# Two local-attention layers with a gated MLP: the MLP's first chunk prepared during the last local windows

## The chip, the cores and the metric

One core of one Trainium2 chip. The metric is the time of the whole kernel on the device, in microseconds (us); all times below are in us unless marked ns. The engines are PE (TensorE, with its weight loads as PEld), DVE (VectorE), ACT (ScalarE), POOL (GpSimd) and SP, which here only issues DMAs. Each takes its own instructions in order, and they wait for one another through semaphores.

## What is computed

The input x is 4 x 1024 tokens of width 256, and xn its layer norm. The output is x + attention(xn) + layers(xn): a causal attention with 16 heads of 16, and two layers of another network. What matters here is one of these layers, cut from the reference:

```
def _layer(x, wqkv, qs, ksc, wo, lg, lb, w1, b1, w2, b2):
    h = shift_token(x)                      # second half of the columns from the token before
    q, k, v = jnp.split(h @ wqkv, 3, axis=-1)          # 8 heads of 64
    q, k = rotary_xpos(l2norm(q) * qs, l2norm(k) * ksc)
    o = local_attention(q, k, v)            # window of 128 tokens and the one before
    x = x + o @ wo
    h = shift_token(x)
    h = (h - mu) / jnp.sqrt(var + 1e-05) * lg + lb
    a, g = jnp.split(h @ w1 + b1, 2, axis=-1)          # 682 each
    return x + (a * jax.nn.gelu(g, approximate=False)) @ w2 + b2
```

## The kernel before

Three programs run one after the other: `project`, `attend` and `local_layers`. Only the last is touched. For each of its two layers l it walks 32 **windows** of 128 tokens (i from 0 to 15, j in 0, 1; window number 2i + j), and then 8 **chunks** of 512 tokens for the MLP (i from 0 to 3, j in 0, 1). All order is written out by hand: each engine has its own list of calls, and every dependence is a semaphore. A matrix product of full precision is made of three products of two rounded parts, HI and LO: ACT or DVE writes HI as a rounded copy, DVE or POOL then subtracts it to get LO (`weights_hi_parts` and `split_weights` for weights; `outputs_hi` and `outputs_lo` for the heads' outputs; `split_input` and `input_lo` for the MLP's input).

**A window** is worked on over several steps. `step(l, i, j)` on PE turns keys and queries of its window (`turn_side`), projects its values, weights the values of the window before (`weighted`), makes the scores, projects keys of the window two ahead, makes the output product of the window before (`project_out`), and turns the normalised probabilities (`turn_prob`). On DVE the same step has the outputs' LO part of the window before (`outputs_lo`, L1690), eight masked maxima (L1674), the scaling of the probabilities (L1684), the residual sum of the window before (`add_residual`, L1699, which signals `y_ready`), and the rotation and norms of the window two ahead (L1656 to L1644). ACT keeps keys and queries (L1485, L1490), copies outputs (L1522) and values, and does the exponentials. POOL adds up the rotated parts (L1085) and raises norms to the power of -1/2 (L1087, L1092). SP stores each finished window to `layer_mid` in DRAM as `y_ready` allows, and loads residuals.

**A chunk** is loaded back from `layer_mid` (`load_f`, L1170 and L1171, 512 KB into `fin[j]` for the input and `load_fres` for the residual). DVE makes the statistics (`deviation`, L1726 to L1732), POOL the power of the variance (`inverse_deviation`, L1097), DVE normalises (`layer_norm`, L1738), PE turns the eight 128 x 128 blocks (`turn_f`, L1377), ACT applies gain and bias (`affine_tiles`, L1551), DVE casts (`split_input`, L1746), POOL subtracts (`input_lo`, L1103). Then `hidden_tiles` makes twelve hidden products (six tiles k of g, five of a), ACT the gelu, DVE the product of both, and `project_hidden` the output. For every chunk but the first of a layer, this preparation is done inside the chunk before. In layer 1 each chunk also turns and adds the output of the causal attention (`attn_in`, L1385).

**The seam** between window 31 and chunk (0, 0) of each layer: SP waits until all windows are stored, then loads. On DVE `split_weights` (L1627) for w1 and w2, `deviation`, `layer_norm` and `split_input` stand behind the last `add_residual`. PE waits for the weights' parts and turns, and then makes the hidden products. ACT's rounded copies of w1 and w2 (L1590) stand in front of step (15, 1).

The buffers of windows and chunks share one arena, `plain`: both start at offset 0, so a chunk's `fin[0]` lies over the windows' inputs. `ps_ft` is the same PSUM memory as `ps_s[0]`, which the windows use for scores.

## Time and profile before

| | |
|---|---|
| time, median of 3 runs (lowest, highest) | 1956.94 (1953.04, 1960.67) |
| the profiled execution's own time | 1951.6 |
| its span, first to last instruction | 1949.8 |
| busy: PE / DVE / ACT / POOL | 1767.2 (91%) / 1456.5 (75%) / 1172.3 (60%) / 817.0 (42%) |
| mean granted clock of PE | 0.957 |

The span is one execution; time outside it is its start and end. Busy shares are means over stages with different limits. `project` and `attend` take about the first 590; layer 0's windows follow until 1027, its chunks until about 1260; layer 1's windows end at about 1697. The two seams are at 1027 to 1043 and at 1696 to 1712.

### The profile page before, as it was taken

To read this page: it belongs to the slowest core of one execution; us is meant where nothing else is said; L and a number is where in the kernel's file an instruction comes from. 1 tells how busy PE (TensorE), PEld (TensorE's weight loads), DVE (VectorE), ACT (ScalarE), POOL (GpSimd) and SP (SyncE) were. 2 spreads that over 40 slices of the span, in tenths; PEclk is the share of its full clock that TensorE was granted. 3 is DMA by queue.
4 is the path that set the end of the run, shared out by engine and by line. 5 is a ranking of instruction groups with operands and counts; after the bars stand their busy time and mean duration, and the time that the engine had idled before them with its cause. 6 is when DMAs were issued, how large, how long until landed. Compare 5 with 4: busy or idle time off the path is not lost.

```text
span 1949.8 us, 42498 instructions
## 1 busy us (share of the span) xinstructions
PE 1767.2 (91%) x14144; PEld 1355.8 (70%) x14144; DVE 1456.5 (75%) x4480; ACT 1172.3 (60%) x2748; POOL 817.0 (42%) x863
## 2 busy tenths in 40 slices
PE   6668999999966999999996999689999999689998
PEld 5554544444525888888875888678888888578888
DVE  6349999999926889888874555378888888655653
ACT  3225888888864777777772333257777777533332
POOL 1002333333324555555533544255555555245554
PEclk9877999999987999999997999889999999989999
DMA  4652222333212111011103221121110110132330
GB/s 163 227 216 78 62 67 74 78 78 78 63 54 74 34 34 34 28 31 34 31 20 100 66 65 54 36 69 34 34 32 27 34 34 29 55 103 65 97 98 33
DMA packets 120927, 127.84 MB, mean 66 GB/s; under 512 B 13588, under 2 KB 104488, under 8 KB 120632
## 3 DMA queue, kind: packets, MB, share of 16 engines
...
q14 instruction: 76, 0.62, 0.1%
...
## 4 chain that ended last, share of the span: by engine, by line
PE 33%; DVE 18%; POOL 12%; issue 3%; ACT 2%; DMA 1%; DVEq 0%; SPq 0%; POOLq 0%; ACTq 0%
PE l_ps_s L1423 6%; PE l_ps_k L404 6%; DVE plain L1684 4%; PE l_ps_h L404 4%; PE l_ps_o L404 4%; POOL plain L1087 3%; POOL plain L1092 3%; PE l_ps_q L404 3%; POOL plain L1085 3%; DVE plain L1738 3%; DVE plain L1674 2%; DVE plain L1656 2%; DVE plain L1660 2%; PE l_ps_s L1312 2%; PE l_ps_o L1335 2%
## 5 line engine op out<-in xcount | busy, mean ns | idle before, releaser
L814 ACT ACTIVATE prob<-ps_t 128x512 f32<-128x512 f32 x576 | 313.3, 598 | 61.6 <-PE ps_t L738 56.4
L1085 POOL TENSOR_TENSOR plain<-plain 128x512 f32<-128x512 f32 x128 | 164.6, 1286 | 401.7 <-DVE plain L1660 391.2
L1505 ACT ACTIVATE plain<-plain 128x256 f32<-128x256 f32 x512 | 253.6, 498 | 69.3 <-DVE plain L1674 68.9
L875 DVE CUSTOM_DVE_ANT_0 ps_s<-ps_s,causal 128x512 f32<-128x512 f32 (+3 forms) x512 | 234.7, 520 | 4.2 <-PE ps_s L699 1.0
L404 PE MATMUL l_ps_k<-wqkv_s,rounded 128*128 128x512 f32 x768 | 217.1, 419 | 10.6 <-DVE rounded L1632 10.4
L596 POOL TENSOR_SCALAR_AFFINE_SELECT prob<-prob 128x256 f32<-128x256 f32 x256 | 99.8, 408 | 276.5 <-ACT prob L814 276.5
L764 PE MATMUL ps_o<-prob,vs 128*32 128x256 f32 (+1 forms) x2816 | 185.5, 352 | 2.9 <-POOL prob L596 0.9
L404 PEld LDWEIGHTS l_ps_k<-wqkv_s,rounded 128*128 128x128 f32 x768 | 137.3, 192 | 60.4 <-issue 19.9
L881 DVE TENSOR_REDUCE minus_far<-ps_s 128x1 f32<-128x512 f32 x256 | 161.8, 683 | 18.5 <-PE ps_s L699 15.3
L1684 DVE TENSOR_SCALAR plain<-plain 128x256 f32<-128x256 f32 x512 | 157.9, 351 | 9.1
L738 PE MATMUL ps_t<-qs,ks 50*128 50x512 f32 (+3 forms) x768 | 145.6, 416 | 6.2 <-ACT prob L814 4.6
L699 PE MATMUL ps_s<-ks,qs 48*128 48x512 f32 (+3 forms) x768 | 131.6, 381 | 20.7 <-PEq L160 11.1
L1323 PE MATMUL l_ps_s<-ident,plain 128*128 128x128 f32 x1024 | 140.1, 280 | 10.2 <-DVE plain L1684 9.4
L1423 PE MATMUL l_ps_s<-w_s,rounded 128*128 128x256 f32 x1088 | 142.9, 286 | 5.2 <-POOL rounded L1111 5.2
L1515 ACT ACTIVATE plain<-l_ps_s 128x512 f32<-128x512 f32 x256 | 140.5, 607 | 6.6 <-PE l_ps_s L1323 1.7
L1323 PEld LDWEIGHTS l_ps_s<-ident,plain 128*128 128x128 f32 x1024 | 115.9, 142 | 36.1 <-DVE plain L1684 27.8
L1423 PEld LDWEIGHTS l_ps_s<-w_s,rounded 128*128 128x128 f32 x1088 | 134.2, 190 | 9.6 <-POOL rounded L1111 7.0
L738 PEld LDWEIGHTS ps_t<-qs,ks 50*128 50x128 f32 x768 | 65.1, 186 | 108.2 <-ACT prob L814 102.6
L1111 POOL TENSOR_TENSOR rounded<-plain,rounded 128x512 fp32r<-128x512 f32 x80 | 103.9, 1299 | 71.2 <-ACT rounded L1559 71.2
L1312 PE MATMUL l_ps_s<-plain 64*128 64x256 f32 x1024 | 127.9, 389 | 2.0 <-ACT plain L1485 2.0
L1335 PEld LDWEIGHTS l_ps_o<-plain,l_values 128*64 128x64 f32 x2048 | 110.7, 137 | 22.9 <-issue 22.9
L1335 PE MATMUL l_ps_o<-plain,l_values 128*64 128x128 f32 x2048 | 126.2, 276 | 0.0
...
## 6 DMA issues: line engine op xcount, KB each, us to landing
...
plain<-layer_in SPq DMA_DIRECT2D x128, 64.0 KB, 1.9
...
```

Source lines behind the costliest of these rows:

```text
L404: mm = pe.matmul(out, stationary(a, f), moving(b, f), start=n == 0, stop=n == len(steps) - 1)
L738: mm = pe.matmul(ps_t[:, bank_of("tile", n, h), at:at + cols], ks[j][r, kt * P:(kt + 1) * P], qs[j][r, lo:lo + cols], start=True, stop=True)
L764: mm = pe.matmul(ps_o[g * VW:(g + 1) * VW, place * P:(place + len(tiles)) * P], vs[j][:, h, kt, :], held, start=(kt, a) == (0, 0), stop=(k ...
L814: act.activation(buffer_of(j, n)[:, h], ps_t[:, bank_of("tile", n, h)], ACT.Exp).then_inc(p_ready, 1)
L875: ins = dve.tensor_tensor_reduce(made, made, causal[:, CHUNK - n:CHUNK], -1.0, -NEG, ALU.add, ALU.min, minus_max[half][:, h, t:t + 1])
L1085: pool.tensor_tensor(side(unit, s), straight[:, s], crossed[:, s], ALU.add).then_inc(added, 1)
L1312: mm = pe.matmul(score_half(p, h2), queries[r, p, :], keys[r, p].rearrange("d s n -> d (s n)"), start=True, stop=True)
L1323: mm = pe.transpose(turned_bank(p)[:, (2 * h2 + s) * P:(2 * h2 + s + 1) * P], prob[p][:, h2, s * P:(s + 1) * P], ident[:])
L1335: mm = pe.matmul(ps_o[h2 * DL:(h2 + 1) * DL, p * P:(p + 1) * P], values[:, s, 2 * p + h2, :], prob_t[p][:, h2, s, :], start=s == 0, stop=s ...
L1423: mm = pe.matmul(where, hid[:, a, f, rows], w2_s[:, b, f, :], start=f == 0 and n == 0 and not final, stop=f == FT and n == 1)
L1505: ins = act.activation(prob[p][:, h2, :], prob[p][:, h2, :], ACT.Exp, bias=minus_max[:, h:h + 1], scale=-1.0, accum_out=row_sum[:, h:h + 1])
L1684: ins = dve.tensor_scalar(prob[p][:, h2, :], prob[p][:, h2, :], row_inv[:, h:h + 1], None, ALU.mult)
```

## The change

On SP the load of chunk (0, 0)'s input is issued after the store of window 27 instead of after that of window 31; so is the first load of `attn_in` in layer 1. `fin[0]`, `attn_in` and the small statistics get memory behind that of the windows, so `plain` grows from 11344 to 13432 words a partition; the other chunk buffers are arranged so that `affine` lies over memory that the last windows no longer use, and in the other arena `ft` and `hid` change places. The first chunk's turned blocks go to `ps_q` and `ps_k` instead of `ps_ft` (`turned_f`). `deviation` is done after step (14, 0), `layer_norm` after step (14, 1), `turn_f` inside step (15, 1), `affine_tiles` and `split_input` after it and ahead of the last window's outputs. ACT's copy of w1 comes before step (15, 0), that of w2 before step (15, 1); DVE's subtractions come after each. The input of chunk (0, 1) and both residuals are still loaded after the last store.

```
             return part.rearrange(f"p ({' '.join(names)}) -> p {' '.join(names)}", **dict(zip(names, shape)))
...
-    plain, rounded = Arena("plain", F32, 11344), Arena("rounded", F32R, 8192)
+    plain, rounded = Arena("plain", F32, 13432), Arena("rounded", F32R, 8192)
     wqkv_s = tensor(ctx, "wqkv_s", [P, 2, KE, 3 * INNER], F32R)
...
     heads = rounded.take(2, PAIRS, P)
...
-    plain.at = rounded.at = 0
-    fin = [plain.take(CT, E) for _ in range(2)]
-    fres = [plain.take(CT, E) for _ in range(2)]
-    fout = [plain.take(CT, E) for _ in range(2)]
-    affine = plain.take(KE, CHUNK)
-    gate = [plain.take(CHUNK) for _ in range(2)]
-    hidden = [plain.take(CHUNK) for _ in range(2)]
+    fin_first, attn_in = plain.take(CT, E), plain.take(CT, E)
     stats, mean_var = plain.take(CT, 6), plain.take(CT, 2)
     var_eps, rstd = plain.take(CT), plain.take(CT)
-    attn_in, x_in = plain.take(CT, E), plain.take(CT, E)
+    beyond = plain.at
+    plain.at = rounded.at = 0
+    gate = [plain.take(CHUNK)]
+    fin = [fin_first, plain.take(CT, E)]
+    fres = [plain.take(CT, E)]
+    affine = plain.take(KE, CHUNK)
+    gate.append(plain.take(CHUNK))
+    fres.append(plain.take(CT, E))
+    fout = [plain.take(CT, E) for _ in range(2)]
+    hidden = [plain.take(CHUNK) for _ in range(2)]
+    x_in = plain.take(CT, E)
+    assert plain.at <= beyond - 2 * CT * E
     attn_t = wo_s[:].rearrange("p s k n -> p (s k n)").rearrange("p (s k n) -> p s k n", s=2, k=KE)
+    hid = rounded.take(2, HT, CHUNK)
     ft = rounded.take(2, KE, CHUNK)
-    hid = rounded.take(2, HT, CHUNK)
...
     ps_h = psum(ctx, "l_ps_h", [P, CHUNK])
...
     def away(i, j, n):
...
         return i + (j + n) // 2, (j + n) % 2
+
+    def turned_f(i, j, f):
+
+        return (ps_q, ps_k)[f] if is_first(i, j) else ps_ft[:, f, :]
...
     def score_half(p, h2):
...
...
                         window(l, i, j)
-                inverse_deviation(l, 0, 0)
+                        if (i, j) == (WI - 1, 0):
+                            inverse_deviation(l, 0, 0)
                 input_lo(l, 0, 0)
...
                 for j in range(2):
+                    sp.wait_ge(mid_out[j], 16 * (WI * l + WI - 3))
+                load_f(l, 0, 0)
+                if last:
+                    load_attn(0)
+                for j in range(2):
                     window(l, WI - 2, j, load_next=False)
...
                     sp.wait_ge(mid_out[j], 16 * WI * (l + 1))
+                load_f(l, 0, 1)
                 for j in range(2):
-                    load_f(l, 0, j)
                     load_fres(l, 0, j)
                 if last:
-                    load_attn(0)
                     load_x(0, 0)
...
                          PAIRS).then_inc(y_made, 1)
...
-            def step(l, i, j, before=True, next2=True, next3=True):
+            def step(l, i, j, before=True, next2=True, next3=True, mlp=False):
                 turn_side(l, i, j, 1)
...
                     project_side(l, *away(i, j, 2), 0)
+                if mlp:
+                    pe.wait_ge(v_kept, WINDOWS * (l + 1))
+                    turn_f(l, 0, 0)
                 for p in range(PAIRS):
...
                     for q in range(CT):
-                        mm = pe.transpose(ps_ft[:, f, q * P:(q + 1) * P], fin[j][:, q, f * P:(f + 1) * P], ident[:])
+                        mm = pe.transpose(turned_f(i, j, f)[:, q * P:(q + 1) * P], fin[j][:, q, f * P:(f + 1) * P], ident[:])
                     mm.then_inc(f_turned, 1)
...
             def turn_attn(i, j):
...
             def hidden_tiles(l, i, j):
                 t = CHUNKS * l + 2 * i + j
+                if is_first(i, j):
+                    pe.wait_ge(y_ready, WINDOWS * (l + 1))
+                    pe.wait_ge(weights_split, 4 * l + 3)
                 pe.wait_ge(f_lo, KE * (t + 1))
...
                 final = l == DEPTH - 1
+                if is_first(i, j):
+                    pe.wait_ge(weights_split, 4 * l + 4)
                 if final:
...
                 step(l, WI - 1, 0, next2=False, next3=False)
-                step(l, WI - 1, 1, next2=False, next3=False)
+                step(l, WI - 1, 1, next2=False, next3=False, mlp=True)
                 for p in range(PAIRS):
...
                 project_out(l, WI - 1, 1)
-                pe.wait_ge(weights_split, 4 * l + 4)
-                turn_f(l, 0, 0)
                 for j in range(2):
...
                         act.wait_ge(f_lo, KE * t)
-                    act.activation(affine[:, f, :], ps_ft[:, f, :], ACT.Identity, bias=gb[:, 1, f:f + 1],
+                    act.activation(affine[:, f, :], turned_f(i, j, f)[:, :], ACT.Identity, bias=gb[:, 1, f:f + 1],
                                    scale=gb[:, 0, f:f + 1]).then_inc(f_affine, 1)
...
             def hidden_hi(t, k, first):
...
                     affine_tiles(l, i + j, 1 - j)
...
-            def weights_hi_parts(parts):
-                at = 0
+            def weights_hi_parts(parts, at=0):
                 for dst, k, cols in parts:
...
                         step(l, i, j)
+                act.wait_ge(weights_in, (QKV_IN + MLP_IN) * (l + 1))
+                weights_hi_parts(((w1_s, KE, W1C),))
                 step(l, WI - 1, 0, next2=False)
-                act.wait_ge(weights_in, (QKV_IN + MLP_IN) * (l + 1))
-                weights_hi_parts(((w1_s, KE, W1C), (w2_s, HT, E)))
+                weights_hi_parts(((w2_s, HT, E),), KE * W1C)
                 step(l, WI - 1, 1, next2=False)
+                affine_tiles(l, 0, 0)
                 outputs_hi(l, WI - 1, 1)
-                affine_tiles(l, 0, 0)
                 for j in range(2):
...
...
         @block.vector
         def _(dve):
-            def split_weights(l, base, parts):
-
-                at = 0
+            def split_weights(l, base, parts, at=0):
+
                 for n, (dst, k, cols) in enumerate(parts):
...
                         step(l, i, j)
-                for j in range(2):
-                    step(l, WI - 1, j, next2=False)
+                        if (i, j) == (WI - 2, 0):
+                            deviation(l, 0, 0)
+                layer_norm(l, 0, 0)
+                step(l, WI - 1, 0, next2=False)
+                dve.wait_ge(weights_in, (QKV_IN + MLP_IN) * (l + 1))
+                split_weights(l, 2, ((w1_s, KE, W1C),))
+                step(l, WI - 1, 1, next2=False)
+                split_weights(l, 3, ((w2_s, HT, E),), KE * W1C)
+                split_input(l, 0, 0)
                 outputs_lo(l, WI - 1, 1)
                 add_residual(l, WI - 1, 1)
-                dve.wait_ge(weights_in, (QKV_IN + MLP_IN) * (l + 1))
-                split_weights(l, 2, ((w1_s, KE, W1C), (w2_s, HT, E)))
-                deviation(l, 0, 0)
-                layer_norm(l, 0, 0)
-                split_input(l, 0, 0)
                 for j in range(2):
...
```

**DVE, between step (14, 0) and step (14, 1)**, before. The first four rows end the rotation of window 30; L1632 is the LO part of window 31's input, and L1690 that of window 28's outputs.

```order
L1656 TENSOR_TENSOR plain<-l_ps_q,rotary 128x512 [waits l_added,l_sq_ready]
L1660 TENSOR_TENSOR plain<-l_ps_q,rotary 128x8x32 x2
L1641 TENSOR_REDUCE l_norm2<-plain 128x8 [waits l_q_inverted,l_sq_ready]
L1644 TENSOR_REDUCE plain<-l_norm2 128x16 [waits l_norm_sum]
L1632 TENSOR_TENSOR rounded<-l_ps_h,rounded 128x256 [waits l_h_hi]
L1690 TENSOR_TENSOR rounded<-l_ps_o,rounded 128x512 [waits l_o_hi]
```

After, at the same place (L1745 to L1751 are the statistics of the chunk, L1651 and L1709 the former L1632 and L1690):

```order
L1675 TENSOR_TENSOR plain<-l_ps_q,rotary 128x512 [waits l_added,l_sq_ready]
L1679 TENSOR_TENSOR plain<-l_ps_q,rotary 128x8x32 x2
L1660 TENSOR_REDUCE l_norm2<-plain 128x8 [waits l_q_inverted,l_sq_ready]
L1663 TENSOR_REDUCE plain<-l_norm2 128x16 [waits l_norm_sum]
L1745 BN_STATS plain<-plain 128x6 [waits l_f_in0]
L1745 BN_STATS plain<-plain 128x6 x3
L1749 BN_AGGR plain<-plain 128x2 [waits l_f_stats]
L1749 BN_AGGR plain<-plain 128x2 x3
L1751 TENSOR_SCALAR plain<-plain 128x4 [waits l_f_aggr]
L1651 TENSOR_TENSOR rounded<-l_ps_h,rounded 128x256 [waits l_h_hi]
L1709 TENSOR_TENSOR rounded<-l_ps_o,rounded 128x512 [waits l_o_hi]
```

Five rows of statistics, with a wait for the chunk's load, stand ahead of the two subtractions.

**DVE, from window 30's last residual sum on**, before; L1627 are the weights' LO parts, L1726 to L1732 the statistics and L1738 the normalisation:

```order
L1699 TENSOR_TENSOR plain<-l_ps_h,plain 128x256 [waits l_mid_out0,l_res_in0,l_y_made]
L1690 TENSOR_TENSOR rounded<-l_ps_o,rounded 128x512 [waits l_o_hi]
L1699 TENSOR_TENSOR plain<-l_ps_h,plain 128x256 [waits l_mid_out1,l_res_in1,l_y_made]
L1627 TENSOR_TENSOR w1_s<-lw_raw,w1_s 128x2816 [waits l_weights_hi,l_weights_in]
L1627 TENSOR_TENSOR w2_s<-lw_raw,w2_s 128x1536 [waits l_weights_hi]
L1726 BN_STATS plain<-plain 128x6 [waits l_f_in0]
L1726 BN_STATS plain<-plain 128x6 x3
L1730 BN_AGGR plain<-plain 128x2 [waits l_f_stats]
L1730 BN_AGGR plain<-plain 128x2 x3
L1732 TENSOR_SCALAR plain<-plain 128x4 [waits l_f_aggr]
L1738 TENSOR_SCALAR plain<-plain 128x256 [waits l_f_rstd]
L1738 TENSOR_SCALAR plain<-plain 128x256 x3
```

After, where only w2's part and the casts (L1765) are left, ahead of window 31's outputs (L1709) and residual sum (L1718):

```order
L1718 TENSOR_TENSOR plain<-l_ps_h,plain 128x256 [waits l_mid_out0,l_res_in0,l_y_made]
L1646 TENSOR_TENSOR w2_s<-lw_raw,w2_s 128x1536 [waits l_weights_hi]
L1765 CAST rounded<-plain 128x512 [waits l_f_affine] x2
L1709 TENSOR_TENSOR rounded<-l_ps_o,rounded 128x512 [waits l_o_hi]
L1718 TENSOR_TENSOR plain<-l_ps_h,plain 128x256 [waits l_mid_out1,l_res_in1,l_y_made]
L1782 SCALAR_TENSOR_TENSOR plain<-l_ps_k,b1_t,plain 128x512 [waits l_gate_ready,l_a_made]
```

The residual sum of window 31 is now followed by the first hidden tile (L1782).

**PE, the output product of window 30**, before (L1323 turns the probabilities of window 31):

```order
L404 MATMUL l_ps_h<-wo_s,rounded 128x256 [waits l_y_ready,l_o_lo]
L404 MATMUL l_ps_h<-wo_s,rounded 128x256 x11
L1323 MATMUL l_ps_s0<-ident,plain 128x128 [waits l_max_ready,l_p_ready]
L1323 MATMUL l_ps_s0<-ident,plain 128x128 x3
L1323 MATMUL l_ps_s0<-ident,plain 128x128 [waits l_max_ready,l_p_ready]
```

After, with the eight blocks of the chunk (L1394) in between:

```order
L404 MATMUL l_ps_h<-wo_s,rounded 128x256 [waits l_y_ready,l_o_lo]
L404 MATMUL l_ps_h<-wo_s,rounded 128x256 x11
L1394 MATMUL l_ps_q<-ident,plain 128x128 [waits l_f_norm,l_v_kept]
L1394 MATMUL l_ps_q<-ident,plain 128x128 x3
L1394 MATMUL l_ps_k<-ident,plain 128x128 x4
L1337 MATMUL l_ps_s0<-ident,plain 128x128 [waits l_max_ready,l_p_ready]
```

The blocks wait for the normalisation and for the kept values, and the probabilities stand behind them.

## Rows read from the trace of the kernel before

**Rows 1.** The chain that ended last, layer 0's seam; columns: start, length, what.
```profile
1043.41 2.93 PE l_ps_h L404 x6
...
1051.91 1.36 PE l_ps_h L404 x6
```

**Rows 2.** PE's timeline, layer 0; start, length, line, operation, count, [idle before <- releaser].
```profile
1012.61 2.00 PE L1312 MATMUL l_ps_s<-plain 64*128 64x256 f32 x16 [0.68 <-ACT plain L1485]
...
1038.02 1.94 PE L1377 MATMUL l_ps_s<-ident,plain 128*128 128x128 f32 x8 [11.18 <-DVE plain L1738]
...
1060.79 1.66 PE L404 MATMUL l_ps_o<-rounded,w_s 128*128 128x512 f32 x6 [0.72 <-DVE plain L1763]
```

**Rows 3.** PE's timeline, layer 1's last windows, seam and first chunk.
```profile
1682.89 2.00 PE L1312 MATMUL l_ps_s<-plain 64*128 64x256 f32 x16 [1.36 <-ACT plain L1485]
...
1706.91 1.94 PE L1377 MATMUL l_ps_s<-ident,plain 128*128 128x128 f32 x8 [10.74 <-DVE plain L1738]
1712.31 1.97 PE L1385 MATMUL l_ps_s<-ident,plain 128*128 128x128 f32 x8 [3.45 <-POOL rounded L1103]
...
1730.61 1.68 PE L404 MATMUL l_ps_o<-rounded,w_s 128*128 128x512 f32 x6 [0.72 <-DVE plain L1763]
```

**Rows 4.** Windows view: stretch, length, busy PE PEld DVE ACT POOL, clock, DMA share, GB/s.
```profile
1006.00:1008.00 2.00, 2.00 (x12) 2.00 (x11) 0.12 (x1) 1.47 (x3) 0.00 (x0) 0.50 0.38 111
...
1655.00:1673.00 18.00, 17.63 (x156) 14.58 (x152) 14.88 (x56) 11.87 (x35) 11.87 (x9) 1.00 0.05 15
...
1712.30:1719.00 6.70, 6.70 (x21) 5.64 (x22) 1.38 (x2) 3.16 (x4) 0.00 (x0) 0.55 0.26 78
```

**Rows 5.** DVE's timeline, layer 1, from step (14, 1) to the chunk.
```profile
1657.05 0.69 DVE L1690 TENSOR_TENSOR rounded<-l_ps_o,rounded 128x512 fp32r<-128x512 f32 x1 [1.29 <-ACT rounded L1522]
...
1669.83 0.69 DVE L1690 TENSOR_TENSOR rounded<-l_ps_o,rounded 128x512 fp32r<-128x512 f32 x1 [1.62 <-ACT rounded L1522]
...
1683.31 0.69 DVE L1690 TENSOR_TENSOR rounded<-l_ps_o,rounded 128x512 fp32r<-128x512 f32 x1 [6.32 <-ACT rounded L1522]
...
1696.55 4.75 DVE L1627 TENSOR_TENSOR w_s<-lw_raw,w_s 128x2816 fp32r<-128x2816 f32 x2
1702.12 1.40 DVE L1726 BATCH_NORM_STATS2 plain<-plain 128x6 f32<-128x256 f32 x4 [0.81 <-DMA plain<-layer_mid]
...
1705.38 1.38 DVE L1738 TENSOR_SCALAR plain<-plain 128x256 f32<-128x256 f32 x4 [1.12 <-POOL plain L1097]
1708.85 0.43 DVE L1746 CAST rounded<-plain 128x512 fp32r<-128x512 f32 x1 [2.08 <-ACT plain L1551]
1709.70 1.21 DVE L1746 CAST rounded<-plain 128x512 fp32r<-128x512 f32 x1 [0.42 <-ACT plain L1551]
```

**Rows 6.** Source view of line 1590, copies of w1 and w2: ns min/median/max.
```profile
L1590 ACT ACTIVATE w_s<-lw_raw x4: 1465/2013/2553, 1007.6 to 1680.4; 128x2816 fp32r<-128x2816 f32 x2, 128x1536 fp32r<-128x1536 f32 x2
```

**Rows 7.** SP's timeline, layer 1: window 27's store, second half of fin[0]'s load.
```profile
1651.53 0.32 SPq L1165 DMA_DIRECT2D layer_mid<-plain  x1
...
1698.83 0.51 SPq L1171 DMA_DIRECT2D plain<-layer_mid  x1
```

**Rows 8.** POOL's timeline, layer 1: second sum of window 31.
```profile
1667.48 1.27 POOL L1085 TENSOR_TENSOR plain<-plain 128x512 f32<-128x512 f32 x1 [0.56 <-DVE plain L1660]
```

**Rows 9.** ACT's timeline, layer 1: output copies of windows 29 and 31, affine tiles.
```profile
1669.20 0.60 ACT L1522 ACTIVATE rounded<-l_ps_o 128x512 fp32r<-128x512 f32 x1 [2.48 <-PE l_ps_o L1335]
...
1693.10 0.60 ACT L1522 ACTIVATE rounded<-l_ps_o 128x512 fp32r<-128x512 f32 x1 [1.31 <-PE l_ps_o L1335]
1708.04 1.63 ACT L1551 ACTIVATE plain<-l_ps_s,gb 128x512 f32<-128x512 f32 x2 [14.34 <-PE l_ps_s L1377]
```

**Rows 10.** Timeline: a power beside two scalings, layer 0; a normalisation in a chunk.
```profile
618.26 1.64 POOL L1092 TENSOR_TENSOR plain<-plain,l_minus_half 128x8 f32<-128x8 f32 x1
...
618.53 0.62 DVE L1684 TENSOR_SCALAR plain<-plain 128x256 f32<-128x256 f32 x2
...
1725.15 4.74 DVE L1738 TENSOR_SCALAR plain<-plain 128x256 f32<-128x256 f32 x4
```

## Prediction

> **What bounds it now.** The page gives PE 91% of the span, so I looked for places where PE stands still, and the change speaks of one: the seam between a layer's last local window and its MLP. First the chain that ended last, then each engine's timeline around both seams, and the windows view for the clock. In layer 0 PE ends the last window's output products at 1026.84 (1038.02 less 11.18 of idle), turns the first MLP chunk in 1.94, waits again, and starts the first hidden product at 1043.41 [rows 1, 2]. In layer 1 it ends the products at 1706.91 - 10.74 = 1696.17 and starts its MLP work at 1712.31, after a second idle of 3.45 [rows 3]. So 16.57 us lie between local work and MLP in layer 0 and 16.14 in layer 1, and everything in them is a chain: store, load, weights split, statistics, power, normalisation, turning, affine, cast, subtraction. The reader is to see one PE row with two digits of idle in each layer. The granted clock is the second effect: the stretch after the seam of layer 1 has 0.55, that is mostly the lower of two levels, while the steady windows have 1.00 with PE busy 17.63 of 18.00 [rows 4]. Six products that take 1.36 at full clock took 2.93 there [rows 1].
>
> **The change, step by step.** I date all steps by layer 1 and name layer 0 where it differs.
>
> (a) The stretch between products and MLP goes. What stays between them is the last residual sum: DVE goes on 0.38 after PE's products end (1696.55 against 1696.17) [rows 3, 5]; I leave 0.45 for it and the start. Gain 16.57 - 0.45 = 16.1 in layer 0, 16.14 - 0.45 = 15.7 in layer 1. This needs all the rest to be ready by then, which (b) to (e) check.
>
> (b) ScalarE's first copy of w1 moves from before the last window's keys to before those of the window ahead. Today PE waits 0.68 (layer 0) and 1.36 (layer 1) for those keys [rows 2, 3], since 2.55 + 1.47 of copying stand before them [rows 6]. With 1.47 alone ScalarE is back in time: gain 0.68 and 1.36.
>
> (c) The statistics come between the last two pairs of windows on DVE, ahead of two instructions on which PE waits. DVE now idles 1.29 before the output subtraction of 1657.05 [rows 5], that is from 1655.76, after some 0.4 for the last input's subtraction, ahead of which the statistics are put: it is free for them at 1655.4. The load is issued behind the store of 1651.53 and a residual load; at some 0.4 for each issue the second half goes at 1652.8. In the seam the second half was issued at 1698.83 and the statistics started at 1702.12, so landing takes 3.3 [rows 5, 7]. By that it lands at 1656.1, 0.7 after DVE is free. The statistics ran from 1702.12 to 1704.26 (1705.38 less 1.12) [rows 5], 2.1, so they end near 1658.2, then come 0.4 of the last input's subtraction and the output subtraction at 1658.5 instead of 1657.05. Behind it stand all maxima of that window, PE's turning of the probabilities waits for these, and PE has nothing to spare there (17.63 of 18.00). Loss 1.5. If the load were there at once, 0.9; if DVE's work hid it wholly, 0. POOL's power of the deviation, 1 us, falls into its idle time.
>
> (d) The normalisation takes the idle 1.62 before 1669.83 [rows 5]: 1.38 alone. When it starts, POOL is in its second sum of a window, which ended 1668.75 against DVE's free time of 1668.21 [rows 5, 8], so up to 0.5 more, together 1.7 to 1.9. ScalarE has 2.55 of w1 copying before the keys; it idles 2.48 there, right behind the queries [rows 9], so PE may wait some 0.1 to 0.2. I take 0.15 beyond (c). Bounds 0 and, if each of four operations waits for a POOL operation, 4.74 - 1.38 = 3.4 [rows 5, 10]; I take the low side for the reason under the rivals. DVE's subtraction for w1 is the larger part of 4.75 for both (2816 of 4352 columns: 3.1) and goes into an idle of 6.32 [rows 5]; uncovered it would cost 3.1. That for w2 (1.7) goes where DVE waits for the last output copy.
>
> (e) At the end ScalarE does two affine operations, 1.63, between turned probabilities and the last output copy, where it idles 1.31 [rows 9]: 0.2. DVE casts both tiles ahead of the last output subtraction, and POOL starts on the first as soon as it is cast: the second cast then took 1.21 instead of 0.43 [rows 5]. In the seam this cost the same, but now the output subtraction, the products and the residual stand behind it. I take 0.8 for both; without collision 0.1. The eight transposes on PE (half of their 1.94, so 1.0 at full clock [rows 3]) stand where PE must wait for DVE's first normalised probabilities, which come after six maxima: nothing, and 1.0 if that cover were gone.
>
> (f) The clock. If PE has no long rest, the first ten groups of hidden products take 10 x 1.36 = 13.6. Today they take 1060.79 - 0.72 - 1043.41 = 16.7 in layer 0, and with the attention's transposes 1730.61 - 0.72 - 1712.31 = 17.6 in layer 1 against some 14.4 [rows 1, 2, 3]. Gain 3.1 each, of which a part is given back: the second chunk's load still waits for the last store, and lands 5.5 after the sum (1696.6 to 1702.12) [rows 5]. Its statistics are then late for the DVE, which must multiply the second and third tile (0.7 each) and normalise (4.74 beside POOL [rows 10]) before the fourth tile: 5.5 + 2.1, not before the third tile's products at 8.2, + 0.7 + 4.74 (up to 5.9 if POOL is caught earlier) + 0.7 = 14.4 to 15.5, where PE would be ready at 13.6. So 1.3 is given back in layer 0, 0.7 in layer 1, whose transposes of the attention give 0.8 more. Gain 1.8 and 2.4. Below: nothing, if the clock falls anyhow.
>
> Sum: layer 0: 16.1 + 0.7 - 1.5 - 0.15 - 0.8 + 1.8 = 16.1. Layer 1: 15.7 + 1.4 - 1.5 - 0.15 - 0.8 + 2.4 = 17.0. Together 33. The profiled execution took 1951.6 (span 1949.8 and 1.8 around it), which gives 1918.5; it lies 5.3 under the median of the runs shown, 1956.9, which gives 1924. I predict the median.
>
> **Rivals.**
> 1. The clock falls anyhow. In layer 0 it stood at 0.50 for 1006 to 1008, in the middle of local work with waits of about a microsecond only [rows 4]; the new seam keeps two rests of one to two microseconds. Then (f) is nothing, -29, and a further fall in the local steps costs 1 to 2 more: 1928 to 1930. Layer 1 shows no such fall before its seam.
> 2. The normalisation waits for POOL each time. In a chunk four operations took 4.74 beside POOL's sums, against 1.38 alone [rows 5, 10]. In the new place the next four POOL operations follow each other closely, two of them powers. That is the mechanism; the price is 3.1 to 3.4 in each layer, all behind the output subtraction: -33 + 6.5 = -26.5, 1930. Against it: two scalings of probabilities on DVE, the same operation on the same shape, took 0.62 together inside a power of POOL that ran from 618.26 to 619.90 [rows 10]; powers don't hold DVE up. The Trainium skill, page SBUF — State Buffer, section SBUF: two separate sides, says that GpSimd or a two-port VectorE operation gets the shared ports for the whole instruction, and the other blocks. By that rule the rival would be the forecast, 1930; the cast of 1.21 agrees with it, the 0.62 inside a power does not.
> 3. Slower. DVE takes its instructions in order, and the wait for the load stands ahead of the whole of window 29's work. PE stands with it. Each microsecond of landing beyond 3.3 costs one, twice in the kernel. The gain is used up at about 16.5 more, a landing of 20; at 25 it is 1956.9 - 33 + 2 x 21.7 = 1967. Against it: the same load landed in 3.3 while the queue had more in it, and in the local stretch DMA had a share of 0.05 [rows 4].
> 4. It doesn't do what it says: the MLP's start waits for something else that is late, as a weight split or the residual sum's store. The products' start names the subtraction of the input, the w1 split and the residual sum; by (c) to (e) the last is the latest by 2 us. If another took its place by the whole seam the time would be 1957.
>
> **How the numbers follow.** Forecast 0.60 (own range 1918 to 1930), rival 1 0.22, rival 2 0.12, rival 3 0.02, rival 4 0.02, and 0.02 for nothing measurable by several small losses. The best case, with statistics hidden and layer 0's local clock falls gone too, is -38: 1919; the three runs before spread over 7.6, and a median shifts by some microseconds for that alone. Range 1916 to 1933. A measurement of this kernel tells about 0.5%, 10 us, from nothing; all of the forecast and of rivals 1 and 2 lie beyond it: faster 0.94, same 0.04, slower 0.02.
>
> **What would show it.** On PE's timeline the two digits of idle are gone, and the first hidden product stands within 1 us of the last residual sum; eight transposes stand ahead of the last window's turned probabilities. On DVE: a wait for the load of 0.7 before the statistics (c), four normalising operations in 1.4 to 1.9 (d; 4.7 for rival 2), a second cast of 1.2 (e), a wait of about 1 for the second chunk's load. The first hidden groups take 1.4 to 1.5 each (f), not 2.7 as now. I am wrong if the statistics' wait is longer than 3 us, or if the clock column shows 0.5 from the last local window into the MLP.

## The result: 1.0 to 1.4% faster, 2 us beyond the range at first

| | us |
|---|---|
| kernel before, first comparison, 4 runs | 1956.01 (1953.04 to 1960.67) |
| changed kernel, first comparison, 4 runs | 1935.2 (1924.43 to 1942.88) |
| ratio, 95% interval | 0.9898 [0.9857, 0.9939] |
| changed kernel, two later comparisons | 1927.5 and 1929.27; ratios 0.9857 [0.9814, 0.99] and 0.9878 [0.9844, 0.9912] |
| changed kernel, median of all 16 runs | 1929.3 (1919.43 to 1942.88) |

The prediction was 1924 (1916 to 1933). Its mechanism is there in both layers, but it is worth some 28 to 29 us, not 33. The rest of the first median arises ahead of the changed code; the runs below show most of it to be scatter. The profiled execution took 1934.66 with a span of 1932.8 (before 1951.6 and 1949.8), and PE is now busy for 92% of it.

Two fixed points serve to read the traces. W is the issue of window 27's store on SP, the last landmark ahead of all that the change moved. K is the time from W to PE's eleventh and last group of hidden products in the first chunk. (The kernel makes eleven groups, two for each of five tiles and one for the sixth, and not twelve.) This group has 0.72 of idle in front of it and ends [rows 2] and [rows 3]. SP's timeline after, start and length first:

```profile
992.79 0.32 SPq L1175 DMA_DIRECT2D layer_mid<-plain  x1
...
1649.06 0.32 SPq L1175 DMA_DIRECT2D layer_mid<-plain  x1
...
1650.39 0.51 SPq L1181 DMA_DIRECT2D plain<-layer_mid  x1
1650.94 0.51 SPq L1187 DMA_DIRECT2D plain<-attn_out  x1
```

From W of layer 0 to W of layer 1 the profile before has 1651.53 [rows 7] - 980.66 = 670.9, the one after 656.3; from there to the span's end 298.3 and 283.7. That is 14.6 and 14.5, 29.1 together. But the first W came at 992.8 instead of 980.7: 12.1 were lost in code that nobody had touched, and only 16.9 showed in the time of the profiled execution.

PE's timeline after, layer 0's last windows and seam (answers [rows 2]):

```profile
1028.05 1.71 PE L404 MATMUL l_ps_h<-wo_s,rounded 128*128 128x256 f32 x12
1029.59 0.60 PE L1394 MATMUL l_ps_q<-ident,plain 128*128 128x128 f32 x4
...
1038.45 1.69 PE L404 MATMUL l_ps_h<-wo_s,rounded 128*128 128x256 f32 x12 [2.15 <-DVE rounded L1709]
1040.66 2.93 PE L404 MATMUL l_ps_h<-rounded,w_s 128*128 128x512 f32 x6 [0.52 <-DVE plain L1718]
1043.39 2.76 PE L404 MATMUL l_ps_k<-rounded,w_s 128*128 128x512 f32 x6
1045.95 1.97 PE L404 MATMUL l_ps_o<-rounded,w_s 128*128 128x512 f32 x6
...
1058.18 1.66 PE L404 MATMUL l_ps_o<-rounded,w_s 128*128 128x512 f32 x6 [0.72 <-DVE plain L1782]
```

And layer 1 (answers [rows 3]):

```profile
1657.80 1.65 PE L404 MATMUL l_ps_k<-wqkv_s,rounded 128*128 128x512 f32 x6 [1.97 <-DVE rounded L1651]
...
1682.05 2.00 PE L1326 MATMUL l_ps_s<-plain 64*128 64x256 f32 x16
...
1694.39 2.15 PE L404 MATMUL l_ps_h<-wo_s,rounded 128*128 128x256 f32 x12 [2.15 <-DVE rounded L1709]
1697.05 1.92 PE L1402 MATMUL l_ps_s<-ident,plain 128*128 128x128 f32 x8 [0.52 <-DVE plain L1718]
1698.67 1.67 PE L404 MATMUL l_ps_h<-rounded,w_s 128*128 128x512 f32 x6
...
1713.31 1.66 PE L404 MATMUL l_ps_o<-rounded,w_s 128*128 128x512 f32 x6 [0.73 <-DVE plain L1782]
```

The idle of over ten us is gone; 0.52 for the residual sum remains, and the wait for the last keys (0.68 and 1.36) has vanished. Two things are worse than before: a wait of 1.97 at 1657.80, and one of 2.15 ahead of the last output products. A third is no better: in layer 0 the first hidden products take 2.93 and 2.76, still at half clock. DVE's timeline after has the causes of the two waits (answers [rows 5]), with a POOL row beside it (answers [rows 8, 10]):

```profile
997.46 1.41 DVE L1745 BATCH_NORM_STATS2 plain<-plain 128x6 f32<-128x256 f32 x4 [0.78 <-DMA plain<-layer_mid]
...
1011.35 1.74 DVE L1757 TENSOR_SCALAR plain<-plain 128x256 f32<-128x256 f32 x4
...
1655.27 1.41 DVE L1745 BATCH_NORM_STATS2 plain<-plain 128x6 f32<-128x256 f32 x4 [2.32 <-DMA plain<-layer_mid]
...
1668.73 1.76 DVE L1757 TENSOR_SCALAR plain<-plain 128x256 f32<-128x256 f32 x4
...
1677.51 3.08 DVE L1646 TENSOR_TENSOR w_s<-lw_raw,w_s 128x2816 fp32r<-128x2816 f32 x1
1682.80 0.69 DVE L1709 TENSOR_TENSOR rounded<-l_ps_o,rounded 128x512 fp32r<-128x512 f32 x1 [2.20 <-ACT rounded L1542]
...
1692.35 1.38 DVE L1765 CAST rounded<-plain 128x512 fp32r<-128x512 f32 x1 [0.24 <-ACT plain L1571]
```

```profile
1010.70 1.28 POOL L1094 TENSOR_TENSOR plain<-plain 128x512 f32<-128x512 f32 x1 [0.55 <-DVE plain L1679]
1011.93 1.69 POOL L1096 TENSOR_TENSOR plain<-plain,l_minus_half 128x8 f32<-128x8 f32 x1
```

ScalarE has the affine tiles ahead of the last output copy (answers [rows 9]); the copies of w1 and w2 still take 2.55 and 1.48 ([rows 6]).

```profile
1690.87 0.78 ACT L1571 ACTIVATE plain<-l_ps_q,gb 128x512 f32<-128x512 f32 x1
1691.54 0.78 ACT L1571 ACTIVATE plain<-l_ps_k,gb 128x512 f32<-128x512 f32 x1
1692.29 0.60 ACT L1542 ACTIVATE rounded<-l_ps_o 128x512 fp32r<-128x512 f32 x1
```

The windows view after (stretch, length, busy PE, PEld, DVE, ACT, POOL, granted clock, DMA share, GB/s; answers [rows 4]):

```profile
130.00:210.00 80.00, 61.81 (x388) 29.09 (x388) 56.50 (x184) 27.93 (x57) 11.12 (x28) 0.54 0.24 78
...
1038.00:1041.00 3.00, 2.03 (x13) 1.83 (x14) 0.82 (x2) 0.25 (x1) 1.16 (x1) 0.84 0.00 0
1041.00:1047.00 6.00, 6.00 (x15) 4.65 (x15) 0.81 (x2) 0.69 (x1) 0.00 (x0) 0.51 0.60 173
1697.00:1704.00 7.00, 6.95 (x31) 6.08 (x32) 3.54 (x7) 4.06 (x6) 0.00 (x0) 0.87 0.56 162
1650.00:1656.00 6.00, 5.83 (x59) 4.50 (x57) 3.65 (x10) 2.94 (x7) 4.93 (x4) 1.00 0.74 215
```

Between 1041 and 1047 PE works all the time, at 0.51. In layer 1 the same stretch has 0.87. The first row is a stretch in the causal attention, where the 12.1 went. The chain that ended last (answers [rows 1]) passes, as it did before, through DVE's normalisation of the second chunk (3.31 at 1056.76 before):

```profile
1040.66 2.93 PE l_ps_h L404 x6
...
1054.15 3.32 DVE plain L1757 x3
```

### The profile page after: what moved, and what is told of

Same layout as the page of the kernel before. It is cut to its first block, busy times and chain, and to the rows that moved or that the text cites. A ratio compares the mean times of both kernels' runs of the same rounds, so it can differ in the third digit from the quotient of the medians.

```text
span 1932.8 us, 42504 instructions
## 1 busy us (share of the span) xinstructions
PE 1777.7 (92%) x14144; PEld 1356.9 (70%) x14144; DVE 1457.4 (75%) x4480; ACT 1171.6 (61%) x2748; POOL 816.7 (42%) x863
## 4 chain that ended last, share of the span: by engine, by line
PE 40%; DVE 15%; POOL 9%; issue 2%; ACT 2%; DMA 1%; DVEq 0%; SPq 0%; POOLq 0%; ACTq 0%
PE l_ps_k L404 8%; PE l_ps_s L1445 6%; PE l_ps_h L404 5%; PE l_ps_q L404 4%; PE l_ps_o L404 4%; PE l_ps_s L1326 3%; PE l_ps_o L1349 3%; DVE plain L1703 3%; PE l_ps_s L1337 3%; DVE plain L1757 2%; POOL plain L1096 2%; POOL plain L1101 2%; DVE plain L1693 2%; DVE plain L1679 2%; POOL plain L1094 2%
## 5 line engine op out<-in xcount | busy, mean ns | idle before, releaser
L764 PE MATMUL ps_o<-prob,vs 128*32 128x256 f32 (+1 forms) x2816 | 191.6, 362 | 2.7 <-POOL prob L596 0.9
L404 PEld LDWEIGHTS l_ps_k<-wqkv_s,rounded 128*128 128x128 f32 x768 | 137.1, 192 | 63.3 <-issue 19.2
L738 PE MATMUL ps_t<-qs,ks 50*128 50x512 f32 (+3 forms) x768 | 149.6, 427 | 6.0 <-ACT prob L814 4.5
```

The lines of the kernel that those rows point to most:

```text
L404: mm = pe.matmul(out, stationary(a, f), moving(b, f), start=n == 0, stop=n == len(steps) - 1)
L738: mm = pe.matmul(ps_t[:, bank_of("tile", n, h), at:at + cols], ks[j][r, kt * P:(kt + 1) * P], qs[j][r, lo:lo + cols], start=True, stop=True)
L764: mm = pe.matmul(ps_o[g * VW:(g + 1) * VW, place * P:(place + len(tiles)) * P], vs[j][:, h, kt, :], held, start=(kt, a) == (0, 0), stop=(k ...
```

## The experiments

All profiles in one table; "clock" is the granted clock of 130 to 210, in the attention, which no kernel here changes. Each of e3 to e10 ran once.

| kernel | us | W, layer 0 | K, layer 0 / 1 | W to W | W to end | clock |
|---|---|---|---|---|---|---|
| before | 1951.6 | 980.7 | 80.1 / 79.1 | 670.9 | 298.3 | 0.74 |
| e2 before again | 1952.2 | 983.7 | 77.9 / 78.5 | 669.2 | 297.4 | 0.70 |
| e3 weights only | 1942.5 | 975.1 | 78.4 / 77.5 | 669.1 | 296.4 | 0.76 |
| changed | 1934.7 | 992.8 | 65.4 / 64.3 | 656.3 | 283.7 | 0.54 |
| e1 changed again | 1933.6 | 990.9 | 65.3 / 65.4 | 655.9 | 285.0 | 0.57 |
| e12 changed, third | 1929.0 | 989.6 | 63.9 / 64.1 | 654.0 | 283.7 | 0.60 |
| e4 weights late | 1942.5 | 992.4 | 69.0 / 69.0 | 659.8 | 288.5 | 0.55 |
| e5 attention load later | 1922.1 | 979.8 | 63.9 / 65.5 | 655.5 | 285.0 | 0.72 |
| e6 load early | 1925.3 | 987.8 | 62.6 / 63.3 | 652.9 | 282.8 | 0.62 |
| e7 cast last | 1926.0 | 986.4 | 63.0 / 63.5 | 654.8 | 283.0 | 0.60 |
| e8 fill | 1919.1 | 977.0 | 63.3 / 64.0 | 655.3 | 284.8 | 0.77 |
| e9 fill, second load early | 1925.8 | 988.3 | 62.5 / 63.2 | 653.0 | 282.7 | 0.62 |
| e10 second load early | 1922.2 | 981.0 | 65.2 / 64.1 | 655.8 | 283.5 | 0.70 |
| e11 all together | 1911.8 | 980.9 | 59.8 / 59.4 | 650.2 | 279.0 | 0.70 |

**Both kernels again (e1, e2).** No edit.

> The changed kernel once more. In the two profiles the stretch that the change touches, from the issue of window 27's store to the first product of the chunk's sixth hidden tile, fell from 80.1 and 79.1 us to 65.4 and 64.3 (layers 0 and 1), 29.6 together, but the whole span only by 17.0: window 27 of layer 0 came 12.1 later, after code that the change does not touch. Theory A (chance): that shift is the moment at which PE's clock comes back to its upper level after the start of the causal attention (about 165 us in the profile of before, about 205 in that of the changed kernel), it varies from execution to execution in both kernels, and over ten executions the difference of the medians comes near 29: a ratio of 0.985. The stretches are again 65.4 and 64.3 within 0.7. Theory B (the change does it, for instance through where its memory or its instructions lie): the start of the local windows is 8 to 12 later in every execution of the changed kernel, and the ratio stays at 0.989 to 0.990.

> The kernel before, as one of the kernels compared. Theory A: its time against itself differs by several us from run to run, its clock comes back at a moment that is not 165 us again, and the start of the local windows moves with that moment alone. Theory B: its local windows start at the same time as in the first profile, within 2 us.

Medians 1927.5 (1919.43 to 1939.7, ratio 0.9857) and 1953.15 (ratio 0.9992 [0.9967, 1.0017]). K came back at 65.3 / 65.4 and 77.9 / 78.5, within 2.3 of the first profiles. The kernel before alone ran from 1943.92 to 1966.6 in 17 runs of this comparison, so a median of three or four runs can lie several microseconds off.

K scatters too. In layer 0 the unchanged code gave 65.4 and 65.3 in two profiles and 63.9 in two others (e12, and e5, whose edit is in layer 1 only). The first two have a stretch of about 4 us at a clock of 0.50 that begins 26 to 28 after W, among the last windows, and the others have none. In layer 1 the changed kernel's profiles with and without such a stretch have 65.4 against 64.3 and 64.1. So 1.2 to 1.5 of a difference in K can be this alone, and the edits below are read against profiles that agree in it.

**Weights alone, and all but the weights (e3, e4).** The first is the kernel before with the splits in the gaps, the second the changed kernel without that:

```
+                act.wait_ge(weights_in, (QKV_IN + MLP_IN) * (l + 1))
+                weights_hi_parts(((w1_s, KE, W1C),))
                 step(l, WI - 1, 0, next2=False)
-                act.wait_ge(weights_in, (QKV_IN + MLP_IN) * (l + 1))
-                weights_hi_parts(((w1_s, KE, W1C), (w2_s, HT, E)))
+                weights_hi_parts(((w2_s, HT, E),), KE * W1C)
```

(ScalarE, from e3; DVE's `split_weights` in the same way. e4 moves both back behind step (15, 0) and behind the last residual sum.)

> The kernel before with one part of the change alone: both weights are split in the gaps, on ACT and DVE, and the chunk is still loaded and prepared after the last window. My account: in the seam of before, DVE's split (4.75) ran beside store and load, and DVE still idled 0.8 for the load, so this part is worth no more than PE's wait for the last window's keys, 0.7 in layer 0 and 1.4 in layer 1, and the stretch is 79.4 and 77.7. Rival: the split stands on the path, and the stretch falls by 4 to 5 in each layer.

> The changed kernel with both weights split where they were before: ACT ahead of step (15, 1), DVE after the last residual sum. My account: with the load hidden nothing covers DVE's split any more; the first hidden product waits 3.1 for w1, ACT's copy costs 0.7 and 1.4 again ahead of the last keys, and the product of the hidden parts needs w2 much later. The stretch is 65.4 + 3.8 = 69.2 and 64.3 + 4.5 = 68.8, and PE's first groups run at half clock in both layers, which adds up to 2 in layer 1. Rival: the split is hidden here as well, and the stretch grows by 1 to 1.5 only.

The weights alone leave the seam as it was, and K is 78.4 / 77.5 for 79.4 and 77.7 expected. PE's timeline of e3:

```profile
1030.71 1.94 PE L1377 MATMUL l_ps_s<-ident,plain 128*128 128x128 f32 x8 [11.15 <-DVE plain L1737]
1036.09 2.93 PE L404 MATMUL l_ps_h<-rounded,w_s 128*128 128x512 f32 x6 [3.44 <-POOL rounded L1103]
```

An idle of 11.15, although 4.75 of splitting had been taken out of the chain in front of it. DVE's timeline of e3 has the reason:

```profile
1025.56 1.41 DVE L1725 BATCH_NORM_STATS2 plain<-plain 128x6 f32<-128x256 f32 x4 [5.55 <-DMA plain<-layer_mid]
```

The load, for which DVE had waited 0.81 [rows 5], is now waited for 5.55: the split had only covered it. In e4, with the chunk prepared and the weights late, 4.4 of the gain in each layer are missing (W to W 659.8 for a mean of 655.4, W to end 288.5 for 284.1), and K is 69.0 in both layers, as expected. PE waits 3.56 ahead of its first hidden products where 0.52 was left:

```profile
1043.97 2.90 PE L404 MATMUL l_ps_h<-rounded,w_s 128*128 128x512 f32 x6 [3.56 <-issue]
```

So in W to W the weights are worth 0.9 alone, the rest of the change 10.2 alone, and both 14.6 together: the splits pay only once the chunk is prepared.

**The attention's load later, the chunk's load earlier (e5, e6).**

```
...
                 load_f(l, 0, 0)
-                if last:
-                    load_attn(0)
                 for j in range(2):
                     window(l, WI - 2, j, load_next=False)
+                if last:
+                    load_attn(0)
```

e6 has this and issues `load_f(l, 0, 0)` two windows earlier, behind window 25's store.

> The changed kernel, but layer 1's first load of the attention's output is issued behind the stores of windows 28 and 29 instead of right behind the chunk's load. Before the statistics DVE waited 0.78 in layer 0, where the load is alone, and 2.32 in layer 1, where it has this one behind it. Theory: the second load takes DMA time from the first. Then the wait in layer 1 falls to 0.8, the load lands 3.3 after its second half was issued instead of 4.9, and the stretch from window 27's store to the sixth hidden tile (64.3 in the first profile, 65.4 in the second) falls by 1.5 in layer 1 and stays 65.4 in layer 0. Rival: layer 1's load is slower for its own reasons; then nothing moves.

> As the one before, and the chunk's load issued two windows earlier, behind window 25's store. Theory: DVE's wait for it is gone in both layers, and the statistics alone remain, 2.1 against DVE's idle of 1.3. PE's wait for the last input's subtraction (0.86 and 1.97) goes to 0 to 0.2. The stretch falls by 0.8 in layer 0 and by 0.8 more in layer 1: 64.6 and 62.0 to 63. Rival: PE has slack there after all and the wait was free; then the stretch stays.

DVE's timeline of e5, layer 1, and of e6:

```profile
1641.47 0.76 DVE L1745 BATCH_NORM_STATS2 plain<-plain 128x6 f32<-128x256 f32 x2 [2.26 <-DMA plain<-layer_mid]
```

```profile
991.63 1.39 DVE L1745 BATCH_NORM_STATS2 plain<-plain 128x6 f32<-128x256 f32 x4
...
1644.55 1.40 DVE L1745 BATCH_NORM_STATS2 plain<-plain 128x6 f32<-128x256 f32 x4
```

My theory that the 512 KB behind the load slow it down in layer 1 fell: with them gone the wait is 2.26, as it was. The early load takes both waits away. K falls to 62.6 / 63.3; against the profiles with the same clock in the last windows that is 1.3 in layer 0 and 2.1 in layer 1.

With the load's place unchanged, DVE waited 1.27 to 2.50 for it in layer 1 (nine profiles) and 0.61 to 1.04 in layer 0. No run changes what makes layer 1 later, but the packets of the DMA queues point at something. The DMA view of e5, 1635.5 to 1643 in 40 slices, has GB/s and the one packet that is not of SP's queue:

```profile
GB/s 0 0 0 164 344 191 6 71 186 355 175 90 128 309 350 339 341 415 328 243 137 25 3 11 8 11 11 22 22 0 0 0 0 0 0 0 0 0 0 0
...
q8 instruction: 1, 0.02, 0.9%
```

That packet holds 16 KB of instructions; it starts 3.4 after W, in the midst of the load, and takes 1.03. Most of the load is over by 1639.5, but some packets trickle at 3 to 22 GB/s until about 1641. In layer 0 no such packet starts before the load has landed (7.0 to 8.8 after W). Of the nine profiles, eight have the packet at 3.1 to 3.4 after W in layer 1 and waits of 1.97 to 2.50; e8 has it at 1.3, just as the load's second half is issued, and a wait of 1.27. So the instruction packet among the load's is the likely cause, not shown by a run that moves it.

**The second cast behind the output subtraction (e7).**

```
...
-                split_input(l, 0, 0)
+                split_input(l, 0, 0, (0,))
                 outputs_lo(l, WI - 1, 1)
+                split_input(l, 0, 0, (1,))
```

> The changed kernel with DVE's second cast moved behind the last output subtraction. In the changed kernel it took 1.38 instead of 0.43 with POOL's subtraction beside it, and PE waited 2.15 for the output subtraction where it waited 1.43 before. Theory: that wait is the cast's, and goes back to 1.4; the stretch falls by 0.7 in each layer (64.7 and 63.6), and the cast, now behind POOL's first subtraction, takes 0.43. Rival: ACT's output copy is what is late; then PE's wait stays over 2.

**Twelve transposes ahead of the last output products (e8).** They write to free PSUM what nobody reads, and fill PE's rest:

```
+                for n in range(12):
+                    pe.transpose(ps_s[1][:, 1, n % 4 * P:(n % 4 + 1) * P], fin[0][:, 0, 0:P], ident[:])
                 project_out(l, WI - 1, 1)
```

> The changed kernel with twelve transposes more on PE between the last weighting and the last output product, whose result nobody uses. In layer 0 both profiles of the changed kernel have PE's first hidden groups at half clock (2.93, 2.76 and 1.8 to 2.0), though PE rests only 2.15 and 0.52 before them. Theory: these rests let the clock fall. Filled for 1.6 of the 2.15 the first groups take 1.4 to 1.6 each in both layers, and the stretch of layer 0 falls by 1.5 to 2.5, to 63 to 64. Rival: the clock falls for what PE did earlier (it also fell in step (15, 0) at 1020), or the filling comes too late; then the first groups take 2.9 again and the stretch stays.

PE's timeline of e7, layer 0, then its DVE, then PE of e8:

```profile
1031.09 1.70 PE L404 MATMUL l_ps_h<-wo_s,rounded 128*128 128x256 f32 x12 [1.42 <-DVE rounded L1709]
1033.30 1.66 PE L404 MATMUL l_ps_h<-rounded,w_s 128*128 128x512 f32 x6 [0.52 <-DVE plain L1718]
1034.80 1.53 PE L404 MATMUL l_ps_k<-rounded,w_s 128*128 128x512 f32 x6
```

```profile
1030.95 0.42 DVE L1765 CAST rounded<-plain 128x512 fp32r<-128x512 f32 x1
...
1038.82 1.41 DVE L1745 BATCH_NORM_STATS2 plain<-plain 128x6 f32<-128x256 f32 x4 [1.71 <-DMA plain<-layer_mid]
```

```profile
1032.54 1.66 PE L404 MATMUL l_ps_o<-rounded,w_s 128*128 128x512 f32 x6 [0.60 <-DVE plain L1784]
...
1040.29 1.78 PE L404 MATMUL l_ps_o<-rounded,w_s 128*128 128x512 f32 x6 [2.02 <-DVE plain L1784]
```

Both keep the clock: the first groups take 1.66 and 1.5 instead of 2.93 and 2.76. The cast took 0.42, not 1.38, since POOL's subtraction of the first tile is over when it starts, and the wait fell from 2.15 to 1.42. K of e7 is 63.0 / 63.5, which against the profiles with the same clock in the last windows is 2.3 and 1.9 less, for 0.7 expected: the moved cast and the clock together. But from the first product to the eleventh group e8 still took 1040.29 - 1023.49 = 16.8, against 17.5 in the changed kernel, and its K of 63.3 / 64.0 is only 0.7 and 0.2 under the profiles that, like it, have no fall in the last windows. The clock's gain comes back as a wait for the second chunk's load (1.71 in e7, 2.38 in e8).

**The second chunk's load early (e9, e10).** `fin[1]` gets memory of its own too, and is loaded ahead of the last two windows' stores; e9 has the transposes beside it, e10 has not.

```
...
-    plain, rounded = Arena("plain", F32, 13432), Arena("rounded", F32R, 8192)
+    plain, rounded = Arena("plain", F32, 14456), Arena("rounded", F32R, 8192)
...
+                load_f(l, 0, 1)
                 for j in range(2):
                     window(l, WI - 1, j, load_next=False, load_residual=False)
                 for j in range(2):
                     sp.wait_ge(mid_out[j], 16 * WI * (l + 1))
-                load_f(l, 0, 1)
```

> e8_fill with one thing more: the input of chunk (0, 1) gets memory of its own too (plain 14456 words) and its load is issued before the stores of windows 30 and 31. Measured from the issue of window 27's store to the first product of the chunk's sixth hidden tile (K), e8 had 63.25 and 63.99, with PE waiting 0.60 at the fourth tile and 2.02 at the sixth, and DVE waiting 2.38 for the second chunk's load. Theory (the clock that PE keeps is given back because that load is late): DVE's wait for it is 0, PE's waits at those two tiles fall to 0 and about 0.7, K is 61.3 and 62.1, and from one layer's window 27 to the other's 653.5 against 655.3. Rival (those waits of PE are for DVE's own work, with or without the load): DVE's wait goes, but K stays at 63 to 64.

> The changed kernel with that early load of chunk (0, 1) alone, without the twelve transposes. Theory: in layer 0 the clock falls as in the changed kernel, PE is itself late, and the load had not been waited for: K as there, 65.3 and 64.3 to 65.4. Rival (moving 512 KB into the last windows' time disturbs the last windows): K is 1 or more longer. Rival 2 (the load was what held the changed kernel too): K is 1 to 2 shorter in both layers.

PE's timeline of e9 and of e10, layer 0:

```profile
1036.13 1.65 PE L404 MATMUL l_ps_h<-rounded,w_s 128*128 128x512 f32 x6 [0.52 <-DVE plain L1720]
...
1050.74 1.66 PE L404 MATMUL l_ps_o<-rounded,w_s 128*128 128x512 f32 x6 [0.71 <-DVE plain L1784]
```

```profile
1028.98 2.93 PE L404 MATMUL l_ps_h<-rounded,w_s 128*128 128x512 f32 x6 [0.52 <-DVE plain L1718]
...
1046.16 1.66 PE L404 MATMUL l_ps_o<-rounded,w_s 128*128 128x512 f32 x6 [0.73 <-DVE plain L1782]
```

From first product to eleventh group e9 takes 14.6, e8 took 16.8 and e10 takes 17.2. The early load is worth 2.2 with the clock kept and nothing with the clock fallen, as the theory has it. K as a whole fell less than expected (62.5 / 63.2 for 61.3 / 62.1), since e9 lost 1.4 ahead of the seam: a fall of the clock at 26 to 31 after W in layer 0, which e8 had not, and in layer 1 a wait of 2.13 on PE for the first load, where e8 had 0.93.

**All of it, beside the changed kernel (e11, e12).** Both loads early (the first two windows earlier than in e6), the statistics in two halves behind steps (13, 0) and (13, 1), the cast last, the transposes.

```
...
+                        if i == WI - 3:
+                            statistics(l, 0, 0, (2 * j, 2 * j + 1))
                         if (i, j) == (WI - 2, 0):
                             deviation(l, 0, 0)
```

> All that helped, together: both chunk inputs loaded early into their own memory (the first behind window 23's store, the attention's output behind window 29's), the statistics done in two parts behind steps (13, 0) and (13, 1), the second cast put behind the last output subtraction, twelve transposes before the last output product. Expected from the single runs: e6_load_early has K 62.6 and 63.3, the cast gives 0.7, the kept clock 2 in layer 0 and 1 in layer 1, the spread statistics up to 0.9: K about 59.2 and 60.7 against 65.3 and 64.3 to 65.4 of the changed kernel, so 10 us less in the whole: 1917, ratio to the kernel before 0.980, to the changed kernel 0.995. Rival (they share one slack): K not under 61.5, and 1922 or more.

> The changed kernel once more. Theory (its distance from its span per layer is fixed, and what varies is when TensorE's clock comes back in the causal attention): K 65.3 and 64.3 to 65.4, from window 27 to window 27 656, from there to the end 284; window 27's store of layer 0 anywhere from 977 to 993; ratio to the kernel before within 0.984 to 0.992. With the clock back in the attention by 170 the span would be 1920 to 1922. Rival (the change makes the clock come back later): 990 to 993 again, as in both runs of it so far.

e11 ran in 1912.06 (1907.13 to 1932.25, 6 runs), a ratio of 0.9804 [0.9756, 0.9852] to the kernel before; e12 in 1929.27 beside it, 0.9878 [0.9844, 0.9912]. PE's timeline of e11:

```profile
1026.03 1.66 PE L404 MATMUL l_ps_h<-rounded,w_s 128*128 128x512 f32 x6 [0.52 <-DVE plain L1722]
...
1040.64 1.66 PE L404 MATMUL l_ps_o<-rounded,w_s 128*128 128x512 f32 x6 [0.72 <-DVE plain L1790]
```

K is 59.8 / 59.4 against a mean of 64.9 / 64.6 in the three profiles of the changed kernel: 10.3 us for both layers, and the gains of the single runs add up (59.2 / 60.7 expected). The medians differ by 17, so some 7 of it lies ahead of W. There the two programs differ only in e11's early load and half of its statistics, and in both the stores of the windows ahead of W follow each other at 12.8; the profiles have the first W at 980.9 and 989.6, with 0.70 and 0.60 in the attention.

**Where that comes from.** The windows view of e3, to be laid beside the first row of the one after:

```profile
130.00:210.00 80.00, 64.56 (x577) 32.09 (x579) 71.28 (x239) 42.12 (x86) 16.67 (x42) 0.76 0.29 86
```

PE is busy nearly as long (64.6 and 61.8), but at 0.76 it gets through 577 recorded instructions, at 0.54 through 388. The attention runs at half clock at first (0.50 at 150 to 160 in every profile), and the moment at which full clock comes back differs from run to run: near 168 here, near 203 in the changed kernel's first profile. From 0 to 130 all fourteen profiles have 0.88 to 0.90. W follows the clock: 975 to 981 at 0.74 or more, 990 to 993 at 0.60 or less, except e7 (986.4 at 0.60).

Is it chance, or does the change bring it about? The three profiles of the changed kernel lie late (989.6 to 992.8), those of before and e3 early (975.1 to 983.7), and other kernels with the change cover nearly the whole of it (977.0 to 992.4). e12's expectation let 990 to 993 stand for the change, and 989.6 does not decide it. The times say more, as they are of more runs. The kernel before has a median of 1955.4 over 43 runs of the three comparisons, the changed one 1929.3 over 16, a difference of 26.1; the two layers give 28.4 (W to W 670.0 less 655.4, W to end 297.9 less 284.1, means of two and three profiles, sums rounded). About 2 us are left. By the means, 1954.3 and 1930.8, 5 are left. A lasting loss of 12 does not fit either figure; one of 2 to 5 is neither shown nor ruled out, with runs that spread over 20 and more. For e11 against e12 the same holds of the 7: six runs each don't settle them.

## Why the prediction failed, step by step

It said 33 and the layers gave 29.1 in the profile, 28.4 in the mean of profiles. Layer 0 / layer 1, predicted and read from the first profiles:

| step | predicted | measured |
|---|---|---|
| (a) seam gone | 16.1 / 15.7 | 16.0 / 15.6 (0.52 left for the residual sum) |
| (b) keys wait gone | 0.7 / 1.4 | 0.7 / 1.4 |
| (c), (d) statistics, normalisation | -1.65 / -1.65 | -2.0 / -3.1 |
| (e) second cast | -0.8 / -0.8 | -0.7 / -0.7 |
| (f) clock, less what is given back | +1.8 / +2.4 | -0.1 / +2.0 |
| not in the sum: clock in the last windows | | +0.9 / -0.5 |
| sum | 16.1 / 17.0 | 14.8 / 14.7 |

(a) is 16.57 and 16.14 less the residual's 0.52 [rows 1 to 3]. (c) and (d) are read from PE: its first wait for the probabilities of window 29's step came 22.2 after W in both layers before, and 24.2 and 25.3 after. (f) is the distance from the MLP's first PE work to the eleventh group: 17.4 and 18.3 before, 17.5 and 16.3 after. The measured terms are read at single places, each to 0.1 or 0.2. That a fall of the clock in layer 0's last windows could go was named with the best case, and that another could come with rival 1; neither was in the sum. Of the two falls that layer 0 had before, one is left after.

**The step that failed most is (f) in layer 0**, sized 1.9 too high: the clock falls anyhow. That was rival 1, given 0.22, and the 0.50 in 1006 to 1008 [rows 4] was a hint that rests of a microsecond are enough here. The prediction took it for a matter of layer 0 alone, since layer 1 showed no such fall; the second profile of the kernel before has one in both layers, 24 to 28 after W. (f) assumed "no long rest", though step (e) had itself lengthened the last rest from 1.43 to about 2.2. That rest, 2.15, goes with the fall: in all six profiles of layer 0 that have it ahead of the seam's 0.52 (changed kernel three times, e5, e6, e10) the first group takes 2.93, and with 1.42 (e7) or 0.70 (e8, e9) it takes 1.65 or 1.66. The fall does not need the 0.52: in five of the six the output products between the two rests are already slow, with 1.88 to 2.69 instead of 1.70. In layer 1 the clock falls too in each of the six, for less long (in the first, the attention's transposes take 1.92, the products then 1.67). Why 2.15 does it and 1.42 does not stays open.

**The second is (c) in layer 1**: landing took 4.9 from the issue at 1650.39 to 1655.27, not the 3.3 that the seam showed, and DVE waited 2.32 instead of 0.7. In layer 0 both were as predicted (3.3 and 0.78). I carried a duration from the seam to another place in the kernel, where in layer 1 a packet of instructions falls among the load's, and took one layer for both. The price of an early landing was in the bounds of (c); that of a late one stood only under rival 3, given 0.02.

**The third is the base.** The three runs before had a median 5.3 above their profiled execution, and I added this to the forecast; the changed kernel's first four had theirs 0.5 above its own. With 29.1 for 33, 1924 becomes 1927.9, which is where the later medians lie (1927.5, 1929.3). The remaining 7 to 1935.2 fit the late clock in the attention, which only the profiled one of these four runs shows; that the later medians agree so well is in part luck, given the scatter. The upper end of the range, 1933, was passed by 2. The range was drawn from the terms' bounds and a spread of 7.6 seen in three runs; the scatter of a single run is over 20.

**What held.** Rival 2 is refuted: the normalisation took 1.74 and 1.76, with a POOL power from 1011.93 to 1013.62 running beside most of it; the 0.36 above 1.38 goes with the end of POOL's sum (until 1011.98), as (d) had it. By the Trainium skill, page SBUF — State Buffer, section SBUF: two separate sides, a GpSimd instruction and a two-port VectorE operation exclude each other for the whole instruction, which here, by an estimate from [rows 10], would have made it some 3 us longer; the trace agrees for POOL's sums and subtractions (the cast, 1.38 in their company and 0.42 in e7) and not for its powers. (d)'s splitting of w1 fits its gap (3.08, then 2.20 of idle). The landing was 4.9, far from the 20 of rival 3, and rival 4 did not come. The give-back of (f) was right in kind and small in layer 0 only because the clock fell first: where e8 keeps the clock it is 2.2, against 1.3 predicted.
